# Pacing of FFN work, late weight chunks and TensorE transposes in an attention and FFN layer

## The diff under test

FFN work is dealt at 4.25 a step and 28 more in a Gelu step, and the transposes count 0.26 each. Of the 96 weight chunks, 80 are done in the first block, at 5/8 a step. The other 16 are loaded into the bias buffer `b2b` and a row buffer of `y1`, and are done in the second block from its step 14 on, one every 2.5 steps. The statistics of h never lie in the step that copies a context out, the first context product of a block moves from step 4 to 7, and the copy of Wo to scratch moves from chunk 64 to chunk 24. All rows are transposed by TensorE in side slots and taken out by VectorE, which drops one pass over the quantized rows. `q2s` has four buffers.

```diff
-RATE = 5.0
+RATE = 4.25
 SHIFT = 3.6
-TR_COST = 0.4
+TR_COST = 0.26
 WO_STEP = 5
-BURST = 26
+BURST = 28
...
+NCH = 96
+NEARLY = 80
+LATE_STEP = STEPS + 14
...
+        self.new_slot("t1", t0, 0, 8, TR_COST)
+        if t0:
+            self.turn(t0 - 1)
         for t in range(t0, t0 + 4):
-            self.rows_in(t, 0, 8)
+            self.rows_in(t, 0, 2)
+            if t > t0:
+                self.turn(t - 1)
+            self.rows_in(t, 2, 8)
+            if t < t0 + 3:
+                self.new_slot("t1", t + 1, 0, 8, TR_COST)
             g = self.step + 1
-            self.gelu[t], self.rms[t] = g, g + 6
+            s0 = self.after_copy(g + 1)
+            s1 = self.after_copy(s0 + 1)
+            self.gelu[t], self.stat[t], self.rms[t] = g, (s0, s1), s1 + 3
             self.not_before(g)
...
-            self.not_before(g + 10)
-        assert self.rms[t0 + 3] + 3 < (fb + 2) * STEPS, self.rms
...
 
...
             if t > t0:
...
-        q2s = [mk(st_all, f"q2s{i}", [128, 1024], F16) for i in range(2)]
+        q2s = [mk(st_all, f"q2s{i}", [128, 1024], F16) for i in range(4)]
...
+        wx = [b2b, y1[NY - 1]]
...
                 if fb == 0:
-                    e.wait_ge(SM["vWq"], 96)
+                    e.wait_ge(SM["vWq"], NEARLY)
...
-            def flip1(t):
-                e.wait_ge(SM["vQ1"], t + 1)
-                if t:
-                    e.wait_ge(SM["pX"], SLOT[("f1", t - 1, 7)] + 1)
-                e.dma_start_transpose(q1f[:], q1b).then_inc(SM["dT1"], 16)
-
-            def flip2(t, q):
-                e.wait_ge(SM["vQ2"], 4 * t + q + 1)
-                if t and q == 0:
-                    e.wait_ge(SM["pX"], SLOT[("f2", t - 1, 1)] + 1)
-                e.dma_start_transpose(q2f[:, 8 * q:8 * q + 8, :], q2b[q % 2]
-                                      ).then_inc(DT2[q % 2], 16)
-
...
-                    if b == 1:
+                    if b == 5:
...
-            for g in range(96):
+            def load_chunk(g):
+                dst, sem, _ = chunk_home(g)
...
+            for g in range(NEARLY):
                 if g >= 4:
                     e.wait_ge(SM["vWq"], g - 3)
-                if g == 64:
+                load_chunk(g)
+                if g == 24:
                     e.dma_start(out=woscr, in_=woT).then_inc(SM["dWOS"], 16)
-                if g < 32 or g >= 64:
...
+                if fb == 1:
+                    e.wait_ge(SM["vWq"], NCH)
...
-            e.wait_ge(SM["dB"], 32)
+            for g in range(NEARLY, NCH):
+                if g >= NEARLY + 2:
+                    e.wait_ge(SM["vWq"], g - 1)
+                load_chunk(g)
+            e.wait_ge(SM["vWq"], NCH)
+            e.dma_start(out=b2b[:], in_=b2r.partition_broadcast(128)
+                        ).then_inc(SM["dB2"], 16)
+            e.wait_ge(SM["dB2"], 16)
...
+                    yield from turn1(4 * fb)
+                    if fb:
+                        yield from turn2(4 * fb - 1)
                     for t in range(4 * fb, 4 * fb + 4):
-                        yield from ffn1(t, 0, 8)
+                        yield from ffn1(t, 0, 2)
+                        if t % 4:
+                            yield from turn2(t - 1)
+                        yield from ffn1(t, 2, 8)
+                        if t % 4 < 3:
+                            yield from turn1(t + 1)
                         if t:
                             for hf in range(2):
                                 yield from ffn2(t - 1, hf)
+                yield from turn2(LATE - 1)
...
-                if t >= LATE:
-                    e.wait_ge(*DONE[SLOT[("t1", t, 0)]])
-                else:
-                    e.wait_ge(SM["dT1"], 16 * (t + 1))
+                e.wait_ge(*DONE[SLOT[("t1", t, 0)]])
+                if t == 0:
+                    e.wait_ge(SM["vWq"], 64)
...
             def ffn2(t, hf):
                 if hf == 0:
-                    if t >= LATE:
-                        e.wait_ge(*DONE[SLOT[("t2", t, 3)]])
-                    else:
-                        e.wait_ge(DT2[0], 32 * (t + 1))
-                        e.wait_ge(DT2[1], 32 * (t + 1))
+                    e.wait_ge(*DONE[SLOT[("t2", t, 3)]])
+                if t == 0 and hf == 0:
+                    e.wait_ge(SM["vWq"], NCH)
...
             def ctx_mult(b):
+                if b % NP == 0 and b:
+                    e.wait_ge(SM["pX"],
+                              SLOT[("wo", 4 * (b // NP) - 1, 1)] + 1)
...
-                    if t and hf == 0:
-                        e.wait_ge(DT2[q], 32 * t)
-                    e.scalar_tensor_tensor(q2s[q][:], hq, 1.0, hq, ALU.mult,
-                                           ALU.mult,
+                    e.scalar_tensor_tensor(q2s[2 * hf + q][:], hq, 1.0, hq,
+                                           ALU.mult, ALU.mult,
...
-                if t > LATE and q == 0:
+                if t and q == 0:
                     e.wait_ge(SM["pX"], SLOT[("t2", t - 1, 3)] + 1)
-                if t <= LATE and q < (4 if t < LATE else 2) and t + q // 2:
-                    e.wait_ge(DT2[q % 2], 32 * t + 16 * (q // 2))
-                r = e.tensor_scalar(q2row(t, q), hs(t, q * 1024, 1024),
-                                    s2c[:, 0:1], RND, ALU.mult, ALU.add)
-                if t < LATE:
-                    e.drain()
-                    r = e.tensor_scalar(q2b[q % 2], q2row(t, q), RND, None,
-                                        ALU.subtract)
-                r.then_inc(SM["vQ2"], 1)
+                e.tensor_scalar(q2s[q][:], hs(t, q * 1024, 1024), s2c[:, 0:1],
+                                RND, ALU.mult, ALU.add
+                                ).then_inc(SM["vQ2"], 1)
...
+                elif kind == "t2":
+                    e.wait_ge(SM["pX"], k + 1)
+                    e.tensor_scalar(
+                        q2f[:, 8 * i:8 * i + 8, :],
+                        xbank(k).bitcast(F16).rearrange(
+                            "p (c q) -> p c q", q=128), RND, None,
+                        ALU.subtract).then_inc(SM["vX"], 1)
...
-                    if s == 4:
+                    if s == (7 if b % NP == 0 and b else 4):
...
                 if qb == 0:
-                    while g < 96 and 4 * g < 3 * (ls + 1):
+                    while g < NEARLY and 8 * g < 5 * (ls + 1):
                         w_chunk(g)
                         g += 1
...
+                while g < NCH and 5 * (g - NEARLY) <= 2 * (p - LATE_STEP):
+                    w_chunk(g)
+                    g += 1
                 for t in range(NTT - 4):
-                    if p == PLAN.gelu[t] + 1:
+                    if p == PLAN.stat[t][0]:
                         h_stats(t, 0)
-                    if p == PLAN.gelu[t] + 2:
+                    if p == PLAN.stat[t][1]:
                         h_stats(t, 1)
                         h_sums(t)
```

More of the change, by code:

```diff
@@ L53, in __init__ @@
         self.ln, self.gelu, self.rms = {}, {}, {}
+        self.stat = {}
         self.step, self.credit, self.free = STEPS, 0.0, 0
@@ L82, in not_before, with after_copy @@
             self.step, self.credit = step, self.share(step)
+    def after_copy(self, step):
+        return step + 1 if step % (NKT // 2) == 0 else step
     def turn(self, t):
@@ L117, in one_block @@
                 self.rows_out(t - 1)
-            self.not_before(g + 10)
-        assert self.rms[t0 + 3] + 3 < (fb + 2) * STEPS, self.rms
+            self.not_before(self.rms[t] + 3)
+        assert self.rms[t0 + 3] + 4 < (fb + 2) * STEPS, self.rms
     def last_block(self):
@@ L180, in build_nc @@
             "dK0", "dK1", "dV0", "dV1", "pSC", "aEX", "pAV", "vEV", "vCTX",
-            "dB", "dWs0", "dWs1", "dWs2", "dWs3", "vWq", "vW2s", "pW2s",
-            "dWO", "dT1", "dT2a", "dT2b", "dXr0", "dXr1", "dXr2", "dXr3", "dXr4", "dXr5",
+            "dB1", "dB2", "dWs0", "dWs1", "dWs2", "dWs3", "dWx0", "dWx1", "vWq", "vW2s", "pW2s",
+            "dWO", "dXr0", "dXr1", "dXr2", "dXr3", "dXr4", "dXr5",
             "pX", "vX", "aX", "aSQ", "vLN", "aLN", "vQ1", "gB2", "aGE", "vSS", "aRR",
@@ L772, in build_nc, with chunk_home @@
         WSEM = [SM[f"dWs{i}"] for i in range(4)]
+        XWSEM = [SM[f"dWx{i}"] for i in range(2)]
+        def chunk_home(g):
+            if g < NEARLY:
+                return wst[g % 4], WSEM[g % 4], 16 * (g // 4 + 1)
+            i = g - NEARLY
+            return wx[i % 2][:], XWSEM[i % 2], 16 * (i // 2 + 1)
         YL = [SM[f"dXr{i}"] for i in range(NY)]
@@ L801, in build_nc @@
         hk = [Kp[i].ap().bitcast(F32) for i in range(2)]
-        qe = [Et[i].ap().bitcast(F16) for i in (4, 5)]
         def spare(t):
@@ L811, in hs @@
             return h[:, lo:lo + n]
[L813 to L816, removed]
         def q2t(t):
             return Vp[0] if spare(t) else q2f
-        q1b = q1s.ap().bitcast(BF16)
-        q2b = [x.ap().bitcast(BF16) for x in q2s]
-        DT2 = [SM["dT2a"], SM["dT2b"]]
         LATE = TAIL[0]
@@ L870, in _ @@
```

(54 more changed lines are left out.)

## The computation

```python
x = x + attention(layernorm(x))        # 16 heads of 64, rotary, softmax, then @ Wo.T
x = x + ffn(layernorm(x))              # x: 4 x 4096 x 1024
# ffn: h = gelu(bitlinear(z, w1, b1)); out = bitlinear(h, w2, b2); 1024 -> 4096 -> 1024
def bitlinear(x, w, b):
    xq = act_quant(rmsnorm(x))         # 8-bit integers times a scale for each row
    wq = weight_quant(w)               # -1, 0 or 1 times mean |w|
    return einsum('bsd,fd->bsf', xq, wq) + b
```

## Baseline

| | before |
|---|---|
| device time, median of 3 runs | 1847.5 us (1834.85 to 1847.76) |
| profiled execution, span of its slowest core | 1840.3 us |
| spans of the other cores | 1820.5 to 1836.2 us |
| mean granted TensorE clock, the cores | 0.954 to 0.958 |
| PE busy | 1510.6 us (82%) |
| ACT busy | 1350.7 us (73%) |
| DVE busy | 1014.0 us (55%) |
| longest wait of ScalarE's exponentials (L1190) for TensorE | 35.2 us |
| wait of TensorE's Wo product for the load of Wo | 32.9 us |
| first exponential of the second block, last one of the fourth | about 622 us, about 1657 us |

### Profiler output for the unedited kernel

The page is one execution under the profiler, slowest core; times in us unless marked ns, Lnnn a source line. Parts: engine busy times, 40 slices in busy tenths (PEclk is TensorE's granted clock), DMA queues, the critical chain, the costliest instruction groups (busy, mean ns, idle before and its releaser), DMA issues.

```text
span 1840.3 us, 44782 instructions; the slowest of 8 cores (1820.5 to 1840.3 us)
## 1 busy us (share of the span) xinstructions
PE 1510.6 (82%) x17050; PEld 596.9 (32%) x17050; DVE 1014.0 (55%) x1469; ACT 1350.7 (73%) x1460; POOL 221.4 (12%) x189
## 2 busy tenths in 40 slices
PE   4887894777775487998978989998889998976997
PEld 2343341222221132333323333333233333322453
DVE  6355451678769655546536366455264466436652
ACT  2454563999998368888996878879878888890543
POOL 3433540121111100000000000000000000000010
PEclk9999897999999698999999999999999999997999
DMA  9876765987885513133262122234211332140000
GB/s 215 256 222 195 219 184 191 305 275 272 198 266 176 192 51 78 56 91 85 68 206 56 56 85 58 89 85 122 104 56 56 90 85 82 59 127 1 13 24 24
DMA packets 137134, 233.23 MB, mean 127 GB/s; under 512 B 70144, under 2 KB 98944, under 8 KB 128416
## 3 DMA queue, kind: packets, MB, share of 16 engines
q1 hardware_dynamic: 105392, 125.39, 22.7%
q0 software_dynamic: 23472, 75.60, 14.1%
q10 hardware_dynamic: 8064, 29.36, 5.5%
HBM read 191.63 MB, written 31.46 MB: 121 GB/s over the span
## 4 chain that ended last, share of the span: by engine, by line
PE 40%; ACT 21%; SPq 13%; issue 8%; DVE 8%; DMA 4%; DVEq 4%; ACTq 1%; POOL 0%; POOLq 0%
ACT Et L1190 19%; PE PS L1032 13%; SPq L308 9%; PE PS L949 8%; PE PS L973 8%; PE PS L1029 7%; SPq L315 4%; PE PS L983 3%; DVEq L1257 2%; DVE wgt L1258 1%; ACT h L1165 1%; DMA h<-w2T 1%; DVE hm L1336 1%; DMA wk_b<-wkE 1%; ACT L1190 1%
## 5 line engine op out<-in xcount | busy, mean ns | idle before, releaser
L1190 ACT ACTIVATE Et<-PS,negG 128x1024 bf16<-128x1024 f32 x1024 | 1061.7, 1145 | 172.9 <-PE PS L952 171.4
L949 PE MATMUL PS<-Qp,Kp 64*128 64x512 bf16 x1024 | 372.2, 387 | 191.1 <-ACT Et L1190 166.0
L952 PE MATMUL PS<-Qp,Kp 64*128 64x512 bf16 x1024 | 378.2, 393 | 0.0
L973 PE MATMUL PS<-Et,Vp 128*32 128x512 bf16 x4096 | 320.9, 395 | 19.8 <-DVEq L1221 19.0
L949 PEld LDWEIGHTS PS<-Qp,Kp 64*128 64x128 bf16 x1024 | 90.8, 93 | 521.7 <-issue 513.7
L983 PE MATMUL PS<-Et,ones_b 128*32 128x512 bf16 x2048 | 200.8, 390 | 0.0
L1032 PE MATMUL PS<-w1q,q1f 128*32 128x512 fp8e4 x3072 | 196.9, 384 | 0.7 <-DVE h L1396 0.6
L1396 DVE SCALAR_TENSOR_TENSOR h<-PS,c1o,b1b 128x512 f32<-128x512 f32 x112 | 82.9, 744 | 204.0 <-PE PS L1032 194.6
L1032 PE MATMUL PS<-w2q,q2f 128*32 128x512 fp8e4 x3072 | 182.5, 381 | 0.0
L660 PE MATMUL PS<-wv_b,zT 128*128 128x512 bf16 x512 | 125.7, 392 | 11.0 <-DMA wv_b<-wvT 6.7
L383 POOL TENSOR_SCALAR zb<-xs,mv,rs 128x1024 bf16<-128x1024 f32 x28 | 105.8, 3779 | 151.4 <-ACT rs L507 137.9
(11 more groups left out here) (149 smaller groups left out, 1670.7 us busy)
## 6 DMA issues: line engine op xcount, KB each, us to landing
h<-w2T POOLq DMA_DIRECT2D x64, 512.0 KB, 5.6
Kp<-kscr SPq DMA_DIRECT2D x31, 1024.0 KB, 5.0
Vp<-vscr SPq DMA_DIRECT2D x31, 1024.0 KB, 6.1
w1a<-w1T ACTq DMA_DIRECT2D x32, 512.0 KB, 7.4
h<-w1T POOLq DMA_DIRECT2D x32, 512.0 KB, 6.5
xs<-x_tm ACTq DMA_DIRECT2D x24, 512.0 KB, 6.6
kscr<-kcs SPq DMA_DIRECT2D x64, 128.0 KB
vscr<-vst SPq DMA_DIRECT2D x64, 128.0 KB, 5.9
```

What stands on the lines that cost most here:

```text
L949: e.matmul(Sp[it % 2][:, 0:512], K[0:64, j * 128:(j + 1) * 128], Q[0:64, :], start=True, stop=True, tile_position=(0, 0), skip_group_check ...
L952: e.matmul(Sp[it % 2][:, 512:1024], K[64:128, j * 128:(j + 1) * 128], Q[64:128, :], start=True, stop=True, tile_position=(64, 0), skip_gro ...
L973: e.matmul(cV(b)[32 * r:32 * r + 32, :], Vp[b % 2][:, j, 32 * r:32 * r + 32], E[:, 512 * (r // 2):512 * (r // 2) + 512], start=(j == 0), s ...
L1190: e.activation(Et[it % NE][:], Sp[it % 2], AF.Exp, bias=negG[:, m:m + 1], scale=SCALE).then_inc(SM["aEX"], 1)
```

## A guess before measuring

It took VectorE's weight chunks before Wo, then TensorE in most steps of the next three blocks, to bound the kernel. Sum: 1847.5 - 33 (stop) - 54 (even spread) + 10 (late chunks) = 1770 us, range 1725 to 1815.

## Timing with the edit

The edit cost 1.2% of the run time.

The changed kernel takes 1869.2 us (median) against 1845.3 us: slower by 1.2%, ratio 1.0116 (95% interval 1.0081 to 1.0150). The forecast was 1770 us, 1725 to 1815. Some executions of every kernel fall into a slower state, in which the cores of one die run at a lower granted clock; medians here are over all executions, ratios and intervals over the others alone, so a ratio can differ a little from that of two medians.

The account below looks back on a forecast made before the run.

Parts of the forecast that it names:

- The stop before the product with Wo: End of first attention block: output products wait for Wo behind 96 chunks, 35 us; leaving 16 for later takes it away, -33 us.
- Even spreading: Next three attention blocks: side work spread evenly takes 302 us plus 25 us of stalls, 327 us; -18 a block, -54 in all.
- 0.24 us a product: Attention steps with five side products: TensorE bounds them, at 0.24 us a unit, from 300 matmuls in 20 us.
- the idle steps at a block's end: Each of the next three attention blocks: 26 empty steps at 2.0 us, beside 102 steps with side work, together 312 us.
- The 345 us a block: The next three attention blocks, 622 to 1657 us, before the change: 312 us of steps and 33 us of stalls each.
- 42 units of work: Side work of an attention block: 160 transposes added as some 42 units, within 1258 x 0.24 = 302 us.
- the waits for the DMA: VectorE's waits for the transposing DMA, 46.4 us in all, go; evacuations of transposes come in their place.
- The stage after attention: After the last attention block: the forecast's sum has no term for it.
- The late chunks: Second attention block: 16 chunks put 33 us of VectorE work in some 95 us, competing with evacuations; +10 us.
- The strongest way to a slower time: VectorE holds both side banks in every step, TensorE waits: 20 us more a block, about 1875 us; chance of slower 0.05.

## Review

### Why the prediction was wrong

The measured outcome, slower by 1.2%, is in the main the sum of two changes of opposite sign. The main cause is that the rows of h and of the normalized x are transposed by TensorE in the side slots of the attention steps: with the transposes given back to the DMA alone, the changed kernel took 1832.9 us instead of 1869.2, 2.0% less, and was faster than the kernel before (ratio 0.9915). The 16 late weight chunks give back 0.7% (1838.6 against 1850.7 us with them alone). The slower, evener pace gives nothing (ratio 0.9994, interval 0.9967 to 1.0021). Together 1.020 x 0.9928 x 0.9994 is 1.012, as measured.

That product hides one more cost, smaller than the intervals of the times. With the transposes given back to the DMA, blocks 3 and 4 take 353.6 and 355.1 us as a mean over the eight cores, but 349.5 and 348.2 with the pace alone and 348.6 each with the late chunks alone. So the rest of the change (the moved statistics of h, the later first context product, four buffers for q2s), or the way it acts with the pace, costs 11 us in these two blocks, which the prediction put at nothing. Which part it is was not separated.

Point by point:

- The stop before the product with Wo was to go whole, 33 us. It went on seven of eight cores (a step of 36.4 us became one of 4.7 to 6.8 us; block 2 with the late chunks alone took 346 to 352 us on the three cores where no chunk was late). On the slowest core 18 us of it stayed, since there VectorE stood some 20 us longer for weights that had not landed. The mechanism was right, the size was not, as the time is the slowest core's: the late chunks alone gave 0.7%, about 13 us.
- Even spreading was to bring each block from 345 to 327 us, 54 us in all. This is the step that failed, and the largest. It priced TensorE's work at 0.24 us a product wherever steps were loaded, and the idle steps at a block's end as lost. Measured, step time rises by only 0.1 us a product, from 2.0 us with none to 2.49 us with five, and the same in steps with four. At a straight price it is all one where the products stand: with the pace alone changed, blocks 3 and 4 took 349.6 and 348.1 us against 347.9 and 348.7. The 345 us a block were also near the truth by luck: they are a third of the time from 622 to 1657 us, but the second block begins at 576 us on that core, and 622 us is where the exponentials start again after the stop. Its three blocks took 381, 351 and 349 us.
- Transposes were counted as 42 units of work that fit in TensorE's time, with their evacuations in place of the waits for the DMA. VectorE's waits did go (46.4 us to 6.9), but that needed no transposes on TensorE: with the DMA doing them again, in the changed kernel with its four buffers, the same line of VectorE was idle for 5.8 us only. Nor did the transposes vanish in TensorE's idle time: in block 3 TensorE was busy for 324.8 us on core 0, and for 309.3 with the transposes by DMA. Their own time is not all of it, as with seven of eight transposes left out the time shrank by 0.5% only, and with evacuations of a sixteenth of the size by 0.5%. The trace shows a further part, the order: a transpose slot fills its bank in 0.6 us and asks at once for the other one, the scores behind it in the program stand too, and in the case shown VectorE came 3 us later, after the copy of a context. The step in which that happens takes 5.5 us on core 0 in block 3, and hardly less or more (5.5 and 5.6 us) with evacuations or transposes cut down, where most steps with four or five products take 2.2 to 2.8. TensorE's waits for VectorE at side work are 27.6 us on core 0 and 3.0 with the transposes by DMA, but most of them lie in block 2, and only 5.4 and 6.4 us in blocks 3 and 4.
- The stage after attention was taken as unchanged. It grew from 183.6 to 193.9 us: the transposes of the last early tile now stand there, ahead of an FFN product, and their evacuation behind the statistics of three tiles. The two TensorE lines, before:

```profile
1689.31 13.98 PE L1029 MATMUL PS<-w1q,q1f 128*128 128x512 fp8e4 x64
```

  and after:

```profile
1690.13 7.07 PE L1046 MATMUL PS<-w1q,q1f 128*128 128x512 fp8e4 x32
1700.43 8.74 PE L1046 MATMUL PS<-w1q,q1f 128*128 128x512 fp8e4 x32 [3.23 <-DVE q2f L1400]
```

  The second half waits 3.2 us for the evacuations and then takes 8.74 us instead of 7.07: after that idle time the granted clock was at 0.5, the lower of its two levels, from 1700.4 to 1703.8 us. That is 5 us; 7 us of the 10 are gone with the transposes by DMA (186.9 us). The other 3 us appear in all kernels with late chunks and were not followed up.
- The late chunks were to cost the second block 10 us. With them alone it took 346 to 352 us on the cores without late weights, against 348 us for a block without chunks, so they cost at most 5.
- The strongest way to a slower time was named, VectorE holding both side banks, and priced at 1875 us with a chance of 0.05. That is close to what happened, though for a part of the slots and not in every step, and the time is near in part by luck: it took the stop away whole (33 us, where about 13 came) and put 60 us on the banks, where the transposes cost 37. It deserved more: VectorE stood at 17.08 us of 20 in the very stall that the prediction cited.

Open: whether the half price of a side product (0.1 us of step time for 0.22 us of TensorE) comes wholly from a loop in which exponentials release scores and scores stand behind side products. With half of a step's side products moved between its two score products the waits of scores for exponentials went from 98.0 to 56.3 us, but 0.2 us of tiling changes a step came in their place. Open too is how the transposes' 2.0% divides between their own time, their evacuations, slots that wait and products that they displace.

### What to carry to other kernels

Before moving work from a DMA to a busy engine, ask not only what it takes there but what it must wait for: a short producer in a ring of two banks has little time of its own to cover a delay of the consumer, and here one such slot behind a 4 us task held TensorE up for 3 us. Price added work by how step times differ between loaded and empty steps: where they rise in a straight line, spreading gains nothing. And take the gain of a removed stop from the slowest core, with the spread of its loads, not from the stop's mean length.

### What the runs showed of the hardware

A change of tiling between 64-row products and 32-column products costs TensorE 0.10 us each way: 0.32 us from start to start instead of 0.22. It made an order with four changes a step as slow as one with two changes and longer waits (ratio 0.9998). The Trainium skill, "TensorEngine Tiling (Array Packing)", section "Tiling Modes", says that changing the tiling mode drains TensorE; the trace agrees, with 0.10 us a change here.

The same loads of weights, in one execution of the kernel with late chunks alone, left VectorE idle before its 48 first passes for 5.5 us on one core and for 26.4 us on another. Why they differ was not looked into.
